# One-hot gates of a product-key expert layer: vl with 32 columns, TensorE in two halves of 64 rows

## The chip, the cores and the metric

The kernel runs on one core of a Trainium2 chip. Times are device microseconds of one execution. A core has TensorE (PE, with its weight loads as PEld), VectorE (DVE), ScalarE (ACT), GpSimd (POOL) and SyncE (SP), which issues the DMAs. Each has its own list of instructions, done in order; the lists meet at semaphores.

## The reference

A linear-attention block is followed by a product-key expert layer over 8192 tokens of 256 numbers. Only the expert layer is touched:

```python
q = batchnorm(x @ w_q)                        # 2 sides x 8 heads x 128
sim = einsum(q, keys)                         # 64 keys per side and head
sx, ix = top_k(sim[0], 8); sy, iy = top_k(sim[1], 8)
scores, pk = top_k(sx[:, None] + sy[None, :], 8)
indices = take(ix * 64 + iy, pk)              # 8 experts of 4096 per head, 64 per token
h = softmax(scores) * gelu(x . down_embed[indices])
out = sum(h * up_embed[indices])
```

## The kernel before

The kernel has three stages: the attention block, a `fold` that prepares the expert tables, and `experts`, from about 1418 us on. `experts` works on 64 subtiles of 128 tokens, one period of its loop each, and never gathers a row: for each subtile it computes the hidden value of all 4096 experts and multiplies it by a gate that is zero for those not chosen.

The 4096 experts are 128 (high part, on partitions) times 32 (low part). In period m the engines do this for a subtile m and prepare the following ones:

- TensorE, `weights(m, j)` (L1548 on), j = 0 to 7: the gates of 16 tokens, group j. Two tokens form a pair. The 128 rows of `uh` (one-hot of the high part, 128 columns) hold the 64 experts of the pair's first token and the 64 of its second. `vl` (one-hot of the low part times the softmax weight, in an upper and a lower f16 part) has 64 columns, 32 for each token, and zeros where row and token differ. A pair needs two matmuls of 64 columns (L1558), a group 16. They go to `ps_a`, two banks. It waits for the one-hots (s_oc) and for the gate before the last (s_g).
- TensorE, `hidden(m+1, j)` (L1542 to L1544): 24 matmuls of 128 columns into `ps_h`; `combine(m-1, j-1)` (L1568 to L1570): 12 of 256 columns into `ps_o`; `sims(m+4)` (L1518, L1521): the similarities in 14 steps, 7 per side, of 512 columns into `ps_s`, two banks; step 0 and step 7 have only three rows. `SIM_AT` lays the steps out over j. `turn(m+1)` (L1530) folds tokens into pairs, four matmuls into a bank `ps_t`, at j = 4.
- VectorE: `gate(m, j)` (L1687) multiplies the hidden values by the gates of group j as soon as s_a counts the group; gate 0 also waits until ScalarE has written all hidden values (s_gh). Between the gates stand the parts of the routing of subtile m+3: `largest` (L1608), `sums`, `indices` (L1619) straight from `ps_s`, `best`, `places`, `normal`, `marks`, of subtile m+2 `experts_of` (L1656), and the one-hots, a quarter of a subtile (one c) at a time: `high_hot` (L1674, 2048 elements a partition) and `low_hot` (L1677, L1679, L1680, 1024 each, with a drain behind the first). `finish` (L1694) adds the residual.
- ScalarE: `high(m, j)` (L1477) copies the gated values to f16 after gate j; `turned` (L1462) copies a quarter of the folded table, from `ps_t`; `gelu(m+1, j)` (L1468) reads `ps_h`; `pad` and `softmax_exp` serve the routing.
- GpSimd: `low(m, j)` (L1415) makes the rest for f16; each also waits for a one-hot of VectorE. `lookup`, `routed` and `decode` serve the routing.

Per step j the order on TensorE is `weights`, `turn` if it is due, `sims`, `hidden`, `combine`; on ScalarE `high`, `turned`, `gelu`. On VectorE the order is written out in `period`.

Of the kernel before, what the change touches and what calls it, by code (L numbers as in the profile page):

```python
# [25 lines left out]
ROUTE = EHI + 2 * ELO + PAIRS + 2 + CAND  # L26
# [831 lines left out]
def fold(nc, fw_q, gamma, beta, keys, up, c_route, cacc, stage, res):  # L858
# [3 lines left out]
    with ExitStack() as ctx:  # L862
# [225 lines left out]
        def _(dve):  # L1088
# [37 lines left out]
            nc.vector.tensor_copy(iotav[:], route[:, EHI:EHI + 2 * ELO])  # L1126
            nc.vector.tensor_copy(fold_f[:], route[:, EHI + 2 * ELO:EHI + 2 * ELO + PAIRS])
# [81 lines left out]
def experts(nc, x1_dram, x2t_dram, out, stage, res):  # L1209
# [10 lines left out]
    with ExitStack() as ctx:  # L1220
# [13 lines left out]
        held = sb("held", [P, 1])  # L1234
        held_p = sb("held_p", [P, 1])
# [18 lines left out]
        rt = sb("rt", [P, 4, FH * TOPK], f16)  # L1254
        rtp = sb("rtp", [P, 4, 2, FH * TOPK], f16)
# [18 lines left out]
        s_sim = sem("e_sim")  # L1274
# [22 lines left out]
        SIM_AT = (0, 0, 0, 0, 0, 0, 5, 10, SIM_STEPS)  # L1297
# [29 lines left out]
        def _(sp):  # L1327
            def load_xs(m, i):
                reach(sp, s_sim, m - 1)
                sp.dma_start(xs[i][:].rearrange("p a c t -> p (a c t)"),  # L1330
                             x2t_v[:, bass.ds(m, 1), :, :].rearrange("p m k t -> p (m k t)")).then_inc(s_xs[i], 16)
# [36 lines left out]
        def _(pool):  # L1368
# [76 lines left out]
        def _(act):  # L1445
# [10 lines left out]

            def turned(m, c):
                if c == 0:
                    act.wait_ge(s_tr, m + 1)
                reach(act, s_oc, NQ * (m - 1) + c + 1)  # L1460
                part = ps_t[:, 0:4 * PAIRS].rearrange("p (a b) -> p a b", a=4)[:, :, c * CP:(c + 1) * CP]
                nc.scalar.activation(rtt[c][:], inner(part, DUP), ACT.Copy).then_inc(s_rtt, 1)  # L1462
# [15 lines left out]

            for j in range(AG):
                gelu(0, 0, j)  # L1480
            softmax_exp(0)
            pad(0)
            softmax_exp(1)
            turned(0, 0)
            turned(0, 1)
            pad(1)
# [19 lines left out]
        def _(pe):  # L1506
            def sims(m, it, i, lo, hi):
# [3 lines left out]
                if lo == 0:  # L1511
                    pe.wait_ge(s_xs[i], it * 16 + 16)
                    reach(pe, s_simu, m)
                for step in range(lo, hi):
                    side, k = step // 7, step % 7
                    cols = slice(side * 512, (side + 1) * 512)
                    if k == 0:
                        last = nc.tensor.matmul(ps_s[:, cols], ones3[:], m_c[:, cols], start=True, stop=False)  # L1518
                    else:
                        c, (xpart, wpart) = (k - 1) // 3, ((0, 0), (0, 1), (1, 0))[(k - 1) % 3]  # L1520
                        last = nc.tensor.matmul(ps_s[:, cols], xs[i][:, xpart, c, :], m_w[:, wpart, c, cols], start=False,  # L1521
                                                stop=k == 6)
                if hi == SIM_STEPS:
                    last.then_inc(s_sim, 1)

            def turn(m):
                pe.wait_ge(s_rtp, m + 1)
                reach(pe, s_rtt, NQ * m)
                for q in range(4):
                    last = nc.tensor.matmul(ps_t[:, q * PAIRS:(q + 1) * PAIRS], rtp[:, q].rearrange("p b k -> p (b k)"), fold_f[:],  # L1530
# [16 lines left out]

            def weights(m, j):  # L1548

                c = j // 2  # L1550
                if j % 2 == 0:
                    pe.wait_ge(s_oc, NQ * m + c + 1)
                reach(pe, s_g, m * AG + j - 1)
                for n in range(8):
                    p = (j % 2) * 8 + n
                    to = ps_a[j % 2][:, :, n, :]
# [281 lines left out]
```

## Time and profile before

| | |
|---|---|
| median of three runs | 3624.07 us (3623.07 to 3626.49) |
| the profiled execution | 3624.16 us |
| its span, first to last instruction | 3622.3 us |
| stage `experts` within it | about 1418 to 3622 us |
| busy share: PE, DVE, ACT, POOL | 85%, 89%, 42%, 56% |
| mean granted TensorE clock | 0.926 |

Idle time of an engine is listed with what ended it ("<-DVE vl L1680": the end of that instruction on VectorE let it go). A granted clock of 1.00 is 2.4 GHz, 0.5 is 1.2 GHz. Durations include an instruction's latency; the distance of two starts tells how long it keeps its engine.

### The profile page before, as it was taken

To read this page: it belongs to the slowest core of one execution; us is meant where nothing else is said; L and a number is where in the kernel's file an instruction comes from. 1 tells how busy PE (TensorE), PEld (TensorE's weight loads), DVE (VectorE), ACT (ScalarE), POOL (GpSimd) and SP (SyncE) were. 2 spreads that over 40 slices of the span, in tenths; PEclk is the share of its full clock that TensorE was granted. 3 is DMA by queue.
4 is the path that set the end of the run, shared out by engine and by line. 5 is a ranking of instruction groups with operands and counts; after the bars stand their busy time and mean duration, and the time that the engine had idled before them with its cause. 6 is when DMAs were issued, how large, how long until landed. Compare 5 with 4: busy or idle time off the path is not lost.

```text
span 3622.3 us, 88015 instructions
## 1 busy us (share of the span) xinstructions
PE 3062.3 (85%) x31299; PEld 2222.9 (61%) x31299; DVE 3238.4 (89%) x8845; ACT 1533.8 (42%) x2229; POOL 2035.4 (56%) x2416
## 2 busy tenths in 40 slices
PE   5888888888888755789889889989988988988988
PEld 2333333333333344577778777777777777777777
DVE  5999999999999946999999999999999999999997
ACT  3233332333333122445545545545545544545544
POOL 3666666666666501555565565655665565565564
PEclk9999998999998966899999999999999999999999
DMA  3111111111111020000000000000000000000000
GB/s 106 30 44 38 32 32 43 35 43 38 32 33 41 29 89 11 10 18 17 12 17 17 14 14 17 14 14 17 16 13 17 15 13 17 17 12 17 17 11 15
DMA packets 87815, 94.30 MB, mean 26 GB/s; under 512 B 13376, under 2 KB 80864, under 8 KB 87104
## 3 DMA queue, kind: packets, MB, share of 16 engines
q1 hardware_dynamic: 87744, 93.39, 8.4%
q8 instruction: 40, 0.66, 0.1%
q14 instruction: 31, 0.25, 0.0%
HBM read 55.60 MB, written 25.17 MB: 22 GB/s over the span
## 4 chain that ended last, share of the span: by engine, by line
PE 31%; DVE 22%; issue 5%; DVEq 2%; POOL 0%; ACT 0%; POOLq 0%
PE ps_s L1521 4%; PE ps_a L1558 4%; DVE i L1619 4%; PE ps_o L1568 4%; PE ps_o L1569 4%; PE ps_o L1570 4%; PE ps_h L1544 3%; PE ps_h L1543 3%; DVE s L1608 3%; PE ps_h L1542 3%; DVE vl L1680 3%; DVE uh L1674 3%; DVE ecode L1656 2%; DVE vl L1677 2%; DVE stage L1687 2%
## 5 line engine op out<-in xcount | busy, mean ns | idle before, releaser
L1415 POOL TENSOR_TENSOR gp<-stage,gp 128x512 f16<-128x512 f32 x512 | 592.1, 1161 | 789.7 <-DVE vl L1680 410.2
L337 POOL TENSOR_TENSOR prod<-state,q_s 128x512 f32<-128x512 f32 x512 | 659.7, 1290 | 446.2 <-DVE state L632 443.1
L1544 PE MATMUL ps_h<-ext,down_t 128*128 128x128 f16 x4096 | 765.1, 228 | 0.0
L1543 PE MATMUL ps_h<-ext,down_t 128*128 128x128 f16 x4096 | 764.2, 228 | 0.0
L1542 PE MATMUL ps_h<-ext,down_t 128*128 128x128 f16 x4096 | 762.7, 227 | 0.4 <-ACT stage L1468 0.3
L1477 ACT ACTIVATE gp<-stage 128x512 f16<-128x512 f32 x512 | 322.5, 630 | 1008.8 <-DVE stage L1687 1007.6
L632 DVE TENSOR_TENSOR_SCAN state<-fb,carry,kv 128x512 f32<-128x512 f32 x512 | 650.6, 1273 | 19.6 <-POOL prod L337 19.6
L796 PE MATMUL o_ps<-prod,red 128*128 128x512 f32 x1024 | 570.4, 640 | 98.1 <-DVE og L569 95.5
L1568 PE MATMUL ps_o<-up_s,gp 128*128 128x256 f16 x2048 | 573.7, 280 | 3.7 <-POOL gp L1415 2.2
L1569 PE MATMUL ps_o<-up_s,gp 128*128 128x256 f16 x2048 | 571.5, 279 | 0.0
L1570 PE MATMUL ps_o<-up_s,gp 128*128 128x256 f16 x2048 | 569.3, 278 | 0.0
L1558 PE MATMUL ps_a<-vl,uh 128*128 128x64 f16 x8192 | 330.1, 195 | 229.4 <-DVE vl L1680 227.8
L1687 DVE SCALAR_TENSOR_TENSOR stage<-ps_a,scl,stage 128x512 f32<-128x512 f32 x512 | 380.2, 743 | 103.4 <-PE ps_a L1558 103.1
L1558 PEld LDWEIGHTS ps_a<-vl,uh 128*128 128x128 f16 x8192 | 301.3, 99 | 272.7 <-DVE vl L1680 144.6
L1543 PEld LDWEIGHTS ps_h<-ext,down_t 128*128 128x128 f16 x4096 | 419.2, 102 | 21.3
L1542 PEld LDWEIGHTS ps_h<-ext,down_t 128*128 128x128 f16 x4096 | 418.8, 102 | 21.9 <-issue 0.4
L1544 PEld LDWEIGHTS ps_h<-ext,down_t 128*128 128x128 f16 x4096 | 420.2, 103 | 0.0
L622 DVE TENSOR_TENSOR kv<-vb,k_s 128x512 f32<-128x512 f32 x512 | 350.4, 687 | 70.1 <-PE vb L788 46.7
L1468 ACT ACTIVATE stage<-ps_h,scl 128x512 f32<-128x512 f32 x512 | 347.0, 678 | 55.5 <-PE ps_h L1544 54.8
L1674 DVE TENSOR_TENSOR uh<-iota,rtt 128x2048 f16<-128x2048 f16 x256 | 344.8, 1347 | 0.0
L796 PEld LDWEIGHTS o_ps<-prod,red 128*128 128x128 f32 x1024 | 208.0, 207 | 174.2 <-DVE og L569 76.0
L788 PE MATMUL vb<-v_s,sel 96*128 96x512 bf16 x512 | 208.3, 407 | 81.7 <-DVE kv L622 77.3
(225 smaller groups left out, 5484.2 us busy)
## 6 DMA issues: line engine op xcount, KB each, us to landing
v_s<-v_p SPq DMA_DIRECT2D x192, 64.0 KB, 2.0
x_in<-in_L_attn_x SPq DMA_DIRECT2D x16, 512.0 KB, 3.9
x_res<-in_L_attn_x SPq DMA_DIRECT2D x16, 512.0 KB, 3.8
x2t_dram<-x2t SPq DMA_DIRECT2D x16, 512.0 KB, 3.0
x_dram<-x SPq DMA_DIRECT2D x16, 512.0 KB, 4.0
exs<-x2t_dram SPq DMA_DIRECT2D x64, 128.0 KB, 2.1
ext<-x2t_dram SPq DMA_DIRECT2D x64, 128.0 KB, 2.0
ex<-x_dram SPq DMA_DIRECT2D x64, 128.0 KB, 2.0
```

Source lines behind the costliest of these rows:

```text
L337: nc.gpsimd.tensor_tensor(prod[:, u % NPROD, :], state[:, u % NS, :], q_s[b][:, u // D, :], ALU.mult).then_inc(s_prod, 1)
L632: nc.vector.tensor_tensor_scan(state[:, u % NS, :], fb[:], kv[:, u % 2, :], carry[b][:, u:u + 1], ALU.mult, ALU.add).then_inc(s_scan, 1)
L796: nc.tensor.matmul(o_ps[:], red[:, u % D, :], prod[:, u % NPROD, :], start=u % D == 0, stop=u % D == D - 1).then_inc(s_red, 1)
L1415: nc.gpsimd.tensor_tensor(gp[i][:, 1, :, ts], gh[i][:, j], gp[i][:, 0, :, ts], ALU.subtract).then_inc(s_gl, 1)
L1542: nc.tensor.matmul(out_k, down_t[:, 0, c, l, :], xt[i][:, 0, c, :], start=c == 0, stop=False)
L1543: nc.tensor.matmul(out_k, down_t[:, 0, c, l, :], xt[i][:, 1, c, :], start=False, stop=False)
L1544: last = nc.tensor.matmul(out_k, down_t[:, 1, c, l, :], xt[i][:, 0, c, :], start=False, stop=c == EG - 1)
L1558: last = nc.tensor.matmul(to, uh[c][:, p, :], vl[c][:, part, p, :].rearrange("p (b l) -> p b l", l=ELO), start=part == 0, stop=part == 1)
L1568: nc.tensor.matmul(ps_o[:, 0:E], gp[i][:, 0, l, :], up_s[:, 0, l, :], start=l == 0, stop=False)
L1569: nc.tensor.matmul(ps_o[:, 0:E], gp[i][:, 0, l, :], up_s[:, 1, l, :], start=False, stop=False)
L1570: last = nc.tensor.matmul(ps_o[:, 0:E], gp[i][:, 1, l, :], up_s[:, 0, l, :], start=False, stop=l == ELO - 1)
L1674: nc.vector.tensor_tensor(split(uh[c][:]), whole(iota), along(c, 0, EHI), ALU.is_equal).then_inc(s_uh, 1)
```

## The change

`vl` has 32 columns: the one-hot of the low part no longer keeps zeros for the other token. `weights(m, j)` does a pair as two halves of the array: rows 0 to 63 hold the first token's experts, rows 64 to 127 the second's, each with its own weight load of 64 x 128 and a matmul of 32 columns. A call takes the first half (b = 0) of group j and, alternating with it, the second half (b = 1) of group j-1; the two write different banks, so `ps_a` has four. s_a counts a group when its second half is done, that is in the next call; a call behind the last loop ends the last group.

To free the banks `ps_s` has one bank instead of two and `ps_t` is gone. ScalarE copies each side of the similarities to SBUF (`similar`, tile `ss`) and the folded table too (`folded`, tile `rtf`); `turn` writes to `ps_s`. `largest` and `indices` read `ss`. The one-hots stand earlier in VectorE's list, `sims` is laid out over j = 0, 1, 5 and 6, `turn` is at j = 3, and the waits of GpSimd's `low` are adapted. The core of the diff:

```diff
-        vl = [sb(f"vl{c}", [P, 2, CP, 2 * ELO], f16) for c in range(NQ)]
+        vl = [sb(f"vl{c}", [P, 2, CP, ELO], f16) for c in range(NQ)]
-        ps_s = ps("ps_s", [P, SIMS])
+        ps_s = ps("ps_s", [P, 512])
-        ps_a = [ps(f"ps_a{i}", [P, 2, 8, ELO]) for i in range(2)]
-        ps_t = ps("ps_t", [P, 512])
+        ps_a = [ps(f"ps_a{i}", [P, 2, 8, ELO]) for i in range(4)]
-        SIM_AT = (0, 0, 0, 0, 0, 0, 5, 10, SIM_STEPS)
+        SIM_AT = (0, 4, 7, 7, 7, 7, 11, 14, SIM_STEPS)
...
             def low(m, i, j, left):
                 pool.wait_ge(s_gp, m * AG + j + 1)
-                if left > 1 or j < 5:
+                if left > 1 or j < 4:
                     if j % 2:
-                        pool.wait_ge(s_uh, NQ * m + (j + 1) // 2 + 2)
+                        pool.wait_ge(s_oc, NQ * m + j // 2 + 3)
                     else:
-                        pool.wait_ge(s_oc, NQ * m + j // 2 + 2)
+                        pool.wait_ge(s_uh, NQ * m + j // 2 + 3)
...
+            def similar(m, i, side):
+                act.wait_ge(s_simh, 2 * m + side + 1)
+                reach(act, s_simu, m - 1)
+                nc.scalar.activation(ss[i][:, side * 512:(side + 1) * 512], ps_s[:], ACT.Copy).then_inc(s_ss, 1)
+            def folded(m):
+                act.wait_ge(s_tr, m + 1)
+                nc.scalar.activation(rtf[:].rearrange("p a b -> p (a b)"), ps_s[:, 0:4 * PAIRS], ACT.Copy).then_inc(s_rtf, 1)
...
                 for j in range(AG):
                     high(m, i, j)
-                    if j in (0, 2):
-                        turned(m, 2 + j // 2)
+                    if j == 1:
+                        turned(m, 3)
+                    if left > 4 and j in (2, 7):
+                        similar(m + 4, i, j // 7)
                     if left > 1:
-                        if j in (4, 6):
-                            turned(m + 1, j // 2 - 2)
+                        if j == 3:
+                            folded(m + 1)
+                        if j in (3, 5, 7):
+                            turned(m + 1, j // 2 - 1)
                         gelu(m + 1, 1 - i, j)
...
             def sims(m, it, i, lo, hi):
                 if lo == 0:
                     pe.wait_ge(s_xs[i], it * 16 + 16)
-                    reach(pe, s_simu, m)
+                    reach(pe, s_ss, 2 * m)
                 for step in range(lo, hi):
+                    if step == 7:
+                        reach(pe, s_rtf, m - 2)
+                        pe.wait_ge(s_ss, 2 * m + 1)
...
+            def turn(m, taken):
                 pe.wait_ge(s_rtp, m + 1)
-                reach(pe, s_rtt, NQ * m)
+                pe.wait_ge(s_ss, taken)
...
+            def gate_row(j, n, b, part):
+                c, p = j // 2, j % 2 * 8 + n
+                rows = slice(b * FH * TOPK, (b + 1) * FH * TOPK)
+                return nc.tensor.matmul(ps_a[j % 4][:, b, n, :], uh[c][rows, p, :], vl[c][rows, part, p, :], start=part == 0,
+                                        stop=part == 1)
             def weights(m, j):
                 if j % 2 == 0:
-                    pe.wait_ge(s_oc, NQ * m + c + 1)
-                reach(pe, s_g, m * AG + j - 1)
+                    pe.wait_ge(s_oc, NQ * m + j // 2 + 1)
+                reach(pe, s_g, m * AG + j - 3)
+                before = j > 0 or not (isinstance(m, int) and m == 0)
+                reach(pe, s_half, m * AG + j)
                 for n in range(8):
                     for part in range(2):
+                        first_half = gate_row(j, n, 0, part)
+                        if before:
+                            last = gate_row((j - 1) % AG, n, 1, part)
+                first_half.then_inc(s_half, 1)
+                if before:
+                    last.then_inc(s_a, 1)
...
                 for j in range(AG):
                     weights(m, j)
-                    if left > 1 and j == 4:
-                        turn(m + 1)
+                    if left > 1 and j == 3:
+                        turn(m + 1, 2 * m + 9 if left > 4 else 2 * SUBTILES)
                     if left > 4:
                         sims(m + 4, *later(it, i, 4), SIM_AT[j], SIM_AT[j + 1])
...
             def period(m, it, i, first, left):   # VectorE, order after
                 gate 0, finish, largest(m + 3), high_hot(m, 2)
                 gate 1, sums, indices 0 to 8, low_hot(m, 2)
                 gate 2, experts_of(m + 2), indices 8 to 11, high_hot(m, 3)
                 gate 3, indices 11 to 16, low_hot(m, 3)
                 gate 4, best, high_hot(m + 1, 0)
                 gate 5, places, low_hot(m + 1, 0)
                 gate 6, normal, marks, high_hot(m + 1, 1)
                 gate 7, low_hot(m + 1, 1)
```

The last block tells VectorE's order after the change in words. In ScalarE's start `similar(0)` stands before the first `gelu`, `similar(1)` behind them, `folded(0)` and `similar(2)` before `softmax_exp(1)`, and `similar(3)` before `pad(1)`.

## Rows read from the trace of the kernel before

**Rows 1.** The page's first part: busy time, share of the span, instructions.

```profile
PE 3062.3 (85%) x31299; PEld 2222.9 (61%) x31299; DVE 3238.4 (89%) x8845; ACT 1533.8 (42%) x2229; POOL 2035.4 (56%) x2416
```
**Rows 2.** Stretches: length, busy us (instructions) per engine, clock, DMA share, GB/s.

```profile
1813.73:1846.10 32.37, 28.83 (x438) 25.12 (x436) 31.52 (x113) 17.01 (x25) 18.16 (x27) 1.00 0.05 16
2049.82:2083.78 33.96, 30.48 (x438) 26.42 (x436) 31.40 (x113) 17.23 (x25) 19.57 (x28) 0.95 0.05 15
2049.82:3301.94 1252.12, 1122.13 (x16062) 975.21 (x16060) 1160.34 (x4108) 636.84 (x925) 727.78 (x1000) 0.95 0.05 16
```
**Rows 3.** Timeline of VectorE in one period: start, us, instruction [idle before].

```profile
2049.15 0.75 DVE L1687 SCALAR_TENSOR_TENSOR stage<-ps_a,scl,stage 128x512 f32<-128x512 f32 x1 [1.56 <-PE ps_a L1558]
2049.82 0.48 DVE L1694 SCALAR_TENSOR_TENSOR ey<-ps_o,scl,ex 128x256 f32<-128x256 f32 x1
...
2052.33 0.67 DVE L1677 TENSOR_TENSOR vl<-iotav,rtt 128x1024 f16<-128x1024 f16 x1
...
2053.69 0.68 DVE L1680 TENSOR_TENSOR vl<-vl,rtt 128x1024 f16<-128x1024 f16 x1
2054.29 0.74 DVE L1687 SCALAR_TENSOR_TENSOR stage<-ps_a,scl,stage 128x512 f32<-128x512 f32 x1
...
2057.37 1.21 DVE L1674 TENSOR_TENSOR uh<-iota,rtt 128x2048 f16<-128x2048 f16 x1
2058.51 0.74 DVE L1687 SCALAR_TENSOR_TENSOR stage<-ps_a,scl,stage 128x512 f32<-128x512 f32 x1
...
2074.03 0.74 DVE L1687 SCALAR_TENSOR_TENSOR stage<-ps_a,scl,stage 128x512 f32<-128x512 f32 x1
...
2075.40 0.68 DVE L1677 TENSOR_TENSOR vl<-iotav,rtt 128x1024 f16<-128x1024 f16 x1
...
2077.73 0.75 DVE L1687 SCALAR_TENSOR_TENSOR stage<-ps_a,scl,stage 128x512 f32<-128x512 f32 x1 [0.28 <-PE ps_a L1558]
...
2080.46 1.22 DVE L1674 TENSOR_TENSOR uh<-iota,rtt 128x2048 f16<-128x2048 f16 x1
```
**Rows 4.** Timeline of TensorE in the same period.

```profile
2048.40 0.63 PE L1558 MATMUL ps_a<-vl,uh 128*128 128x64 f16 x16
2048.86 0.22 PE L1542 MATMUL ps_h<-ext,down_t 128*128 128x128 f16 x1
...
2050.20 0.63 PE L1558 MATMUL ps_a<-vl,uh 128*128 128x64 f16 x16
...
2056.25 0.27 PE L1568 MATMUL ps_o<-up_s,gp 128*128 128x256 f16 x1
...
2057.56 0.63 PE L1558 MATMUL ps_a<-vl,uh 128*128 128x64 f16 x16
...
2063.37 0.64 PE L1558 MATMUL ps_a<-vl,uh 128*128 128x64 f16 x16 [2.53 <-DVE vl L1680]
...
2068.26 0.63 PE L1558 MATMUL ps_a<-vl,uh 128*128 128x64 f16 x16
2068.82 0.38 PE L1518 MATMUL ps_s<-m_c,ones 3*128 3x512 bf16 x1
2069.13 1.04 PE L1521 MATMUL ps_s<-m_w,exs 128*128 128x512 f16 x4
2070.01 0.22 PE L1542 MATMUL ps_h<-ext,down_t 128*128 128x128 f16 x1
```
**Rows 5.** Timeline of ScalarE in the same period; then `gelu` and `turned` grouped over 2000:2500.

```profile
2055.07 0.63 ACT L1477 ACTIVATE gp<-stage 128x512 f16<-128x512 f32 x1 [3.01 <-DVE stage L1687]
2055.61 0.67 ACT L1468 ACTIVATE stage<-ps_h,scl 128x512 f32<-128x512 f32 x1
...
L1468 ACT ACTIVATE stage<-ps_h,scl 128x512 f32<-128x512 f32 x118 | 80.0, 678 | 11.2 <-PE ps_h L1544 11.0
L1462 ACT ACTIVATE rtt<-ps_t 128x1024 f16<-128x1024 f32 x60 | 60.3, 1005 | 0.0
```
**Rows 6.** GpSimd's `low`, grouped over 2000:2500: busy us, mean ns | idle before.

```profile
L1415 POOL TENSOR_TENSOR gp<-stage,gp 128x512 f16<-128x512 f32 x119 | 137.2, 1158 | 186.4 <-DVE vl L1680 95.5 <-DVE uh L1674 86.3 <-issue 4.7
```

More of the change, by code:

```diff
@@ L25 @@
 AG = P // 16
-ROUTE = EHI + 2 * ELO + PAIRS + 2 + CAND
+ROUTE = EHI + ELO + PAIRS + 2 + CAND
 XSCALE = 1024.0
@@ L1254, in experts @@
         rt = sb("rt", [P, 4, FH * TOPK], f16)
+        ss = [sb(f"ss{i}", [P, SIMS]) for i in range(2)]
+        rtf = sb("rtf", [P, 4, PAIRS], f16)
         rtp = sb("rtp", [P, 4, 2, FH * TOPK], f16)
@@ L1477, in high @@
                 nc.scalar.activation(gp[i][:, 0, :, ts], gh[i][:, j], ACT.Copy).then_inc(s_gp, 1)
+            for side in range(2):
+                similar(0, 0, side)
             for j in range(AG):
                 gelu(0, 0, j)
+            for side in range(2):
+                similar(1, 1, side)
             softmax_exp(0)
             pad(0)
+            folded(0)
+            for side in range(2):
+                similar(2, 0, side)
             softmax_exp(1)
@@ L1485, in _ @@
             turned(0, 1)
+            turned(0, 2)
+            for side in range(2):
+                similar(3, 1, side)
             pad(1)
@@ L1546, in hidden, with weights_end @@
                 last.then_inc(s_h, 1)
+            def gate_row(j, n, b, part):
[3 more added lines that the diff above has]
+                                        stop=part == 1)
             def weights(m, j):
-                c = j // 2
                 if j % 2 == 0:
-                    pe.wait_ge(s_oc, NQ * m + c + 1)
-                reach(pe, s_g, m * AG + j - 1)
+                    pe.wait_ge(s_oc, NQ * m + j // 2 + 1)
+                reach(pe, s_g, m * AG + j - 3)
+                before = j > 0 or not (isinstance(m, int) and m == 0)
+                reach(pe, s_half, m * AG + j)
                 for n in range(8):
-                    p = (j % 2) * 8 + n
-                    to = ps_a[j % 2][:, :, n, :]
                     for part in range(2):
-                        last = nc.tensor.matmul(to, uh[c][:, p, :], vl[c][:, part, p, :].rearrange("p (b l) -> p b l", l=ELO),
-                                                start=part == 0, stop=part == 1)
+                        first_half = gate_row(j, n, 0, part)
[4 more added lines that the diff above has]
+                    last.then_inc(s_a, 1)
+            def weights_end():
+                pe.wait_ge(s_half, SUBTILES * AG)
+                for n in range(8):
+                    for part in range(2):
+                        last = gate_row(AG - 1, n, 1, part)
                 last.then_inc(s_a, 1)
@@ L1577, in _ @@
             sims(1, 0, 1, 0, SIM_STEPS)
-            turn(0)
+            turn(0, 4)
+            pe.wait_ge(s_rtf, 1)
             sims(2, 1, 0, 0, SIM_STEPS)
@@ L1709, in _ @@
             high_hot(0, 1)
+            low_hot(0, 1)
             def period(m, it, i, first, left):
@@ L1715, in period @@
                 if left > 3:
-                    largest(m + 3)
-                low_hot(m, 1)
+                    largest(m + 3, 1 - i)
+                high_hot(m, 2)
                 gate(m, i, 1)
                 if left > 3:
-                    indices(m + 3, 0, 8)
                     sums(m + 3)
-                high_hot(m, 2)
+                    indices(m + 3, 1 - i, 0, 8)
+                low_hot(m, 2)
                 gate(m, i, 2)
@@ L1726, in period @@
                 if left > 3:
-                    indices(m + 3, 8, 11)
-                low_hot(m, 2)
+                    indices(m + 3, 1 - i, 8, 11)
+                high_hot(m, 3)
                 gate(m, i, 3)
                 if left > 3:
-                    indices(m + 3, 11, QG)
-                high_hot(m, 3)
+                    indices(m + 3, 1 - i, 11, QG)
+                low_hot(m, 3)
                 gate(m, i, 4)
@@ L1735, in period @@
                     best(m + 3)
-                low_hot(m, 3)
+                if left > 1:
+                    high_hot(m + 1, 0)
                 gate(m, i, 5)
@@ L1740, in period @@
                 if left > 1:
-                    high_hot(m + 1, 0)
+                    low_hot(m + 1, 0)
                 gate(m, i, 6)
@@ L1744, in period @@
                     normal(m + 3)
-                if left > 1:
-                    low_hot(m + 1, 0)
-                gate(m, i, 7)
-                if left > 3:
                     marks(m + 3)
@@ L1751, in period @@
                     high_hot(m + 1, 1)
+                gate(m, i, 7)
+                if left > 1:
+                    low_hot(m + 1, 1)
             passes(dve, period)
@@ L1779, in build @@
             sb("iota", [P, EHI], f16),
-            sb("iotav", [P, 2 * ELO], f16),
+            sb("iotav", [P, ELO], f16),
             sb("iotac", [P, CAND], f16),
```

58 lines of the change are left out of this document (30 added, 28 removed).

## The prediction

> **What bounds the kernel now.** I read the summary first [rows 1]: VectorE 89% busy, TensorE 85%, so neither is simply the bound and a stage has to be looked at. The table by stretches [rows 2] gives the expert stage. It repeats one period per subtile of 128 tokens: 33.96 us from one `finish` on VectorE to the next when the granted clock averages 0.95 (a part at 1.2 GHz, the rest at 2.4), and 32.37 us when it stays at 1.00. Over the long stretch, 1252.12 us for 37 periods, the mean is 33.84. So one fall of the clock costs 33.96 - 32.37 = 1.6 us of a period. VectorE is busy for about 31.4 of it. The timelines then show how the two engines lean on each other: VectorE waits for TensorE only before gate 0, 1.56 us, and gate 7, 0.28 [rows 3], while TensorE stands for 2.53 us before `weights` of group 4, waiting for a one-hot (`vl`, L1680) [rows 4]. Full-clock work of TensorE in a period, from [rows 4]: eight `weights` at 0.46 (2048.40 to 2048.86), eight `hidden` at 1.34 (2048.86 to 2050.20), eight `combine` at 1.31 (2056.25 to 2057.56), fourteen similarity matmuls at about 0.22 with 0.2 more for each of two three-row ones, 3.4, and the fold (four of 64 columns), 0.12: 28.4 us. VectorE has the longer list, so a cut there should pay, if nothing else closes.
>
> **The change part by part.** *Halved `vl`.* Twelve VectorE instructions a period go from 1024 to 512 elements. From [rows 3] one takes 0.60 (2053.69 to 2054.29), and a `uh` of 2048 takes 1.14, so 0.06 is fixed and 512 elements take 0.33. A `low_hot` falls from 1.96 (2052.33 to 2054.29) by 3 x 0.27 to 1.15: 3.2 us a period off VectorE. `MAX8` and `FIND_INDEX8` now read SBUF copies; no row shows both sources for the same size, so I take nothing, with 0.3 us a period either way.
>
> *Two halves of 64 rows.* A `weights` group becomes 32 matmuls of 32 columns with 32 weight loads instead of 16 of 64 columns. Call its time w. The trace has no f16 matmul on 64 rows. Now a load and a matmul together take 0.46/16 = 29 ns. If the halves run wholly side by side, w stays 0.46; if a matmul of a half takes as long as one does now, w is 0.92. The only matmul on few rows among full ones is the three-row one: the last `weights` matmul before it ends its slot at 2068.26 + 0.46 = 2068.72, it starts at 2068.82, and keeps the next for 0.31 instead of 0.22 [rows 4]. So a change of rows costs about 0.1 on entering and 0.1 on leaving; each group may pay that, so 0 to 0.2 more: w lies between 0.46 and 1.12. I take 0.69, half way between full overlap and none, and no change of rows, as 64 rows is nearer to 128 than 3 is. The Trainium skill (TensorEngine Tiling (Array Packing), Key Properties) says that changing the tiling mode drains TensorE, which the 0.1 us at the three-row matmul agrees with; by it w would be 0.89 and the forecast some 60 us higher. The Trainium skill (TensorE: Matmul & The Clock Gate, Part 3) says that matmuls on different row groups start about 4 ns apart; no run here shows that, and by it w would be 0.46 and the forecast some 70 us lower.
>
> *Second half a step late.* Group j is complete, and s_a counts it, only at the end of `weights` j+1. So each gate moves one TensorE step later.
>
> *One similarity bank and ScalarE copies.* `ps_s` shrinks to one bank, shared by side 0, side 1 and the fold, and ScalarE empties it in between. ScalarE adds two copies of 128x512 and one of 128x256 a period. It is busy for 17.2 of 34 us [rows 2], so its load is hidden. Its order is not. In period m `similar(m+4, 0)` stands behind `high(m, 2)`, which waits for gate 2, which waits for the end of `weights(m, 3)`; and TensorE's very next instruction, `turn(m+1)`, waits for that copy. In the same way `similar(m+4, 1)` stands behind `high(m, 7)`, which waits for gate 7, which waits for the end of `weights(m+1, 0)`; and the next instruction of TensorE, step 0 of the similarities, waits for it. Behind each wait the whole TensorE queue stands: `hidden`, `combine` and the next `weights`. The shortest such wait, with VectorE idle at the gate: 0.29 from the last issue of `weights` to the gate (2048.40 + 0.46 to 2049.15), 0.78 from gate to `high` (2054.29 to 2055.07), 0.54 for `high`, a copy of 0.68 as for `gelu` of the same shape [rows 3 to 5], 0.05 for the semaphore (a gate of 0.74 from 2054.29 lets `high` start at 2055.07): 2.34 us, twice a period. Before, both banks and the fold's own bank gave these waits no place.
>
> *What else moves.* `turned` reads SBUF and is due earlier; `gelu(m+1, 7)`, for which gate 0 waits, is now behind `similar` and `turned`: 0.78 + 0.54 + 0.68 + 1.00 + 0.68 = 3.7 us after gate 7 [rows 5], less than the 4.75 + w below, so hidden; were the similarities not there, it would be the next to wait for. POOL's last `low` waits for `low_hot(m+1, 1)` and ends 0.67 + 1.15 + 1.16 = 3.0 us after gate 7 [rows 3, 6]; TensorE wants it behind gate 0, at the earliest 4.75 us after gate 7, so hidden. SP's load of `exs` waits for the same event as before under another name: nothing.
>
> **The sum.** With these orders a closed chain goes round once a period. Gate 2 to `turn`: 0.78 + 0.54 + 0.68 + 0.05 = 2.05. From there TensorE up to gate 6: fold 0.12, four times `hidden` and `combine` 4 x 2.65, similarities of four steps with a three-row one 1.07 and of three 0.66, four w, 0.29: 12.74 + 4w. VectorE from gate 6 to gate 7 in the new order: gate and `normal` 1.37 (2074.03 to 2075.40), `marks` 2.06 (2077.73 to 2080.46 less a gate of 0.67), a `uh` 1.14: 4.57. Gate 7 to the similarities 2.05, four steps 1.07, `hidden` 1.34, w, 0.29: 4.75 + w to gate 0. VectorE from gate 0 to gate 2: 3.18 (2049.15 to 2052.33), `uh` 1.14, gate with indices and sums 3.08 (2054.29 to 2057.37), `low_hot` 1.15: 8.55 [rows 3, 4]. Together 32.66 + 5w at full clock: 35.0 for w = 0.46, 36.1 for 0.69, 38.3 for 1.12. Now the clock: the standstill of 2.53 us is followed by a part at 1.2 GHz in nearly every period (mean 0.95) and that costs 1.6. The new standstills are at least 2.34; the one before `turn` is longer, since VectorE's 8.55 from gate 0 outlasts TensorE's way from there, 6.0 + 2w: 0.29 + 8.55 + 2.05 - 7.4 = 3.5 for w = 0.69. Behind both TensorE is on the chain. So I take a fall at each: 36.1 + 3.2 = 39.3 us a period.
>
> **How the numbers follow.** Sixty of the 64 periods have similarities to compute; each gains 39.3 - 33.84 = 5.5 us, 330 together. In the start `softmax_exp(1)` now comes behind two sides of similarities, 2 x 1.5 at full clock, and their copies, 2 x 0.68: some 4 us; the last four periods, without these waits, pay about 0.2 x 8 each less what VectorE saves: 2 at most. Against the profiled execution's 3624.16 us (the median of the runs, 3624.07, is the same): 3624 + 330 + 6 = 3960 us.
>
> **The rivals.** *A, the halves gain nothing.* w is 0.92 to 1.12, by changes of rows: 37.3 to 38.3 plus 3.2: 4030 to 4090 us. For it: a load and a matmul take 29 ns now whatever is on the rows, and the three-row rows; against: no row has two halves that could overlap. *B, the clock falls once or not at all*, as 2.34 us is less than 2.53, and in some periods the wait of today brings no fall ((33.96 - 33.84) x 37 / 1.6, about 3 of 37): 36.1 to 37.7, 3770 to 3865 us (3800 with w = 0.46 and one fall). *C, faster:* the 3.2 us of VectorE come through: if TensorE reached `turn` and step 0 at least 2.4 us after their copies, it would not stand there, and the period were the larger of VectorE's 32.4 - 3.2 = 29.2 and TensorE's 28.4 + 8 x 0.23 = 30.2: 3624 - 62 x 3.6, about 3400 us. It decides only if the copies hang on a gate one step earlier than the list says; the written order speaks against it. *D, the change of `vl` and the waits cancel*, within 0.2%: the period would have to be 33.7 to 34.0, below the smallest chain of 35.0.
>
> Chances: forecast 0.50, A 0.20, B 0.23, C 0.05, D 0.02. So faster 0.05, same 0.02, slower 0.93 (0.2%, 7 us, is about what a measurement here tells from no change). The range takes w from 0.46 with one fall to 1.12 with two: 3790 to 4090.
>
> **What would show it.** Right: in a period TensorE idles before the fold's matmuls and before the three-row matmul of step 0, both put down to ScalarE's copy of `ps_s`, 2.3 us or more each; VectorE waits at gates 3 to 6 and 0 for `ps_a`; `vl` at some 0.35 us; clock near 0.91 with two falls a period. Wrong: no idle there (C); `weights` groups of another length than 0.7 (read w off their starts); a single fall or none (B); `turn` waiting for something else than the copy.

## The result and the profile after

The changed kernel takes 3997.77 us (median, 3994.07 to 4001.79) against 3625.28 us of the kernel before, run beside it: a ratio of 1.1032, with a 95% interval of 1.1018 to 1.1046. The execution in the profile took 3999.6 us, its span is 3997.8 us. So the change costs some 372 us; 336 were forecast.

The page's first part, as [rows 1]: busy time, share of the span, instructions.

```profile
PE 3222.7 (81%) x39491; PEld 2275.9 (57%) x39491; DVE 3049.6 (76%) x8845; ACT 1623.8 (41%) x2421; POOL 1963.5 (49%) x2416
```

VectorE is busy for 189 us less than in [rows 1], as the change wants, and its share fell from 89% to 76%: the time is not in the sum of its work. The table by stretches, as [rows 2], for one period and for 43:

```profile
2087.16:2127.81 40.65, 33.52 (x564) 27.52 (x563) 28.27 (x113) 18.60 (x28) 18.53 (x27) 0.88 0.05 15
2087.16:3800.34 1713.18, 1416.14 (x24168) 1175.72 (x24167) 1223.14 (x4775) 799.73 (x1204) 796.90 (x1161) 0.89 0.05 15
```

A period is 1713.18 / 43 = 39.84 us, where [rows 2] have 33.84; VectorE is busy for 28.4 of it instead of 31.4, TensorE for 32.9 in place of 30.3, at a mean granted clock of 0.89 in place of 0.95. Both engines have more idle time than before. What ended it, summed over 2000 to 2500 us (12.5 periods; engine and line that waited, what released it, us in total, times, longest):

```profile
DVE stage L1735 <- PE ps_a L1582: 128.7, 67, 4.8
...
PE ps_s L1560 <- ACT ss L1466: 60.7, 13, 4.9
...
PE ps_s L1548 <- ACT ss L1466: 26.3, 13, 2.0
```

Once a period TensorE stands before the fold of `turn` (L1560), 60.7 / 13 = 4.7 us, and once before step 0 of the similarities (L1548), 2.0 us, and both times ScalarE's copy `similar` (L1466) lets it go. VectorE waits for about 10 us a period at the gates (L1735) for `ps_a`. Neither of the first two is in the trace of before. The order around the longer one, in the timelines of VectorE, ScalarE, GpSimd and TensorE (start, us, instruction, idle before):

```profile
2086.49 0.75 DVE L1735 SCALAR_TENSOR_TENSOR stage<-ps_a,scl,stage 128x512 f32<-128x512 f32 x1 [3.74 <-PE ps_a L1582]
...
2092.05 1.42 DVE L62 TENSOR_TENSOR cand<-s 128x32 f32<-128x32 f32 x1
...
2095.23 0.40 DVE L1725 TENSOR_TENSOR vl<-iotav,rtt 128x512 f16<-128x512 f16 x1
2095.71 0.43 DVE L1727 TENSOR_TENSOR vl<-vl,rtt 128x512 f16<-128x512 f16 x1
2096.05 0.42 DVE L1728 TENSOR_TENSOR vl<-vl,rtt 128x512 f16<-128x512 f16 x1
2096.39 0.74 DVE L1735 SCALAR_TENSOR_TENSOR stage<-ps_a,scl,stage 128x512 f32<-128x512 f32 x1
...
2104.45 0.75 DVE L1735 SCALAR_TENSOR_TENSOR stage<-ps_a,scl,stage 128x512 f32<-128x512 f32 x1 [4.21 <-PE ps_a L1582]
```

```profile
2097.16 0.63 ACT L1490 ACTIVATE gp<-stage 128x512 f16<-128x512 f32 x1 [3.51 <-DVE stage L1735]
2097.70 0.58 ACT L1466 ACTIVATE ss<-ps_s 128x512 f32<-128x512 f32 x1
```

```profile
2092.00 1.42 POOL L1390 TENSOR_TENSOR ohc<-oh,code 128x640 f32<-128x640 f16 x1
```

```profile
2089.88 0.27 PE L1616 MATMUL ps_o<-up_s,gp 128*128 128x256 f16 x1
2090.09 0.56 PE L1582 MATMUL ps_a<-vl,uh 64*128 64x32 f16 x32
2090.59 0.23 PE L1572 MATMUL ps_h<-ext,down_t 128*128 128x128 f16 x1
...
2093.34 0.57 PE L1582 MATMUL ps_a<-vl,uh 64*128 64x32 f16 x32
2098.33 0.40 PE L1560 MATMUL ps_s<-fold_f,rtp 128*128 128x64 f16 x4 [4.42 <-ACT ss L1466]
...
2123.20 0.39 PE L1548 MATMUL ps_s<-m_c,ones 3*128 3x512 bf16 x1 [2.02 <-ACT ss L1466]
```

Read it as a chain: gate 2 at 2096.39, `high` at 2097.16, the copy at 2097.70, the fold at 2098.33. The copy reads `ps_s`, which TensorE filled in step 1; it comes so late only because it stands behind `high(m, 2)`. TensorE's last work before the fold, the `weights` at 2093.34, completes the group of gate 2. The group of gate 3 is completed by the `weights` that stand behind the fold in TensorE's list, so VectorE is idle for 4.21 us before gate 3 (2104.45). Each engine waits for the other in turn. Gate 2 itself has no idle time before it: from gate 0 to gate 2 VectorE works all the time, so its own work there is a link of the chain too.

### The profile page after: what moved, and what is told of

The parts are those of the page before. It is cut to its first block, busy times and chain, and to the rows that moved or that the text cites. A ratio compares the mean times of both kernels' runs of the same rounds, so it can differ in the third digit from the quotient of the medians.

```text
span 3997.8 us, 105161 instructions
## 1 busy us (share of the span) xinstructions
PE 3222.7 (81%) x39491; PEld 2275.9 (57%) x39491; DVE 3049.6 (76%) x8845; ACT 1623.8 (41%) x2421; POOL 1963.5 (49%) x2416
## 4 chain that ended last, share of the span: by engine, by line
PE 41%; DVE 15%; issue 4%; ACT 2%; DVEq 1%; ACTq 0%; POOL 0%; POOLq 0%
PE ps_h L1572 6%; PE ps_h L1574 5%; PE ps_h L1573 5%; PE ps_a L1582 5%; PE ps_o L1614 5%; PE ps_o L1615 5%; PE ps_o L1616 5%; PE ps_s L1551 4%; DVE stage L1735 3%; DVE i L1667 3%; DVE s L1656 2%; DVE cand L62 2%; ACT ss L1466 2%; DVE uh L1722 1%; PE ps_s L1548 1%
## 5 line engine op out<-in xcount | busy, mean ns | idle before, releaser
L1735 DVE SCALAR_TENSOR_TENSOR stage<-ps_a,scl,stage 128x512 f32<-128x512 f32 x512 | 383.5, 749 | 659.7 <-PE ps_a L1582 653.0
L1572 PE MATMUL ps_h<-ext,down_t 128*128 128x128 f16 x4096 | 828.3, 238 | 9.9 <-ACT stage L1481 9.9
L1574 PE MATMUL ps_h<-ext,down_t 128*128 128x128 f16 x4096 | 828.3, 238 | 0.0
L1573 PE MATMUL ps_h<-ext,down_t 128*128 128x128 f16 x4096 | 828.1, 238 | 0.0
L1614 PE MATMUL ps_o<-up_s,gp 128*128 128x256 f16 x2048 | 582.4, 284 | 5.0 <-DVE ey L1742 3.7
L1615 PE MATMUL ps_o<-up_s,gp 128*128 128x256 f16 x2048 | 580.7, 284 | 0.0
L1616 PE MATMUL ps_o<-up_s,gp 128*128 128x256 f16 x2048 | 578.6, 283 | 0.0
L1572 PEld LDWEIGHTS ps_h<-ext,down_t 128*128 128x128 f16 x4096 | 442.5, 108 | 51.6 <-ACT stage L1481 10.9
L1573 PEld LDWEIGHTS ps_h<-ext,down_t 128*128 128x128 f16 x4096 | 442.8, 108 | 33.8 <-issue 9.5
L1574 PEld LDWEIGHTS ps_h<-ext,down_t 128*128 128x128 f16 x4096 | 444.1, 108 | 0.0
L1481 ACT ACTIVATE stage<-ps_h,scl 128x512 f32<-128x512 f32 x512 | 344.9, 674 | 5.1 <-PE ps_h L1574 4.3
L1582 PEld LDWEIGHTS ps_a<-vl,uh 64*128 64x128 f16 x16384 | 242.7, 93 | 142.8 <-issue 123.2
L1582 PE MATMUL ps_a<-vl,uh 64*128 64x32 f16 x16384 | 297.0, 175 | 31.5 <-DVE vl L1728 15.6
L1722 DVE TENSOR_TENSOR uh<-iota,rtt 128x2048 f16<-128x2048 f16 x256 | 313.2, 1223 | 0.0
L1475 ACT ACTIVATE rtt<-rtf 128x1024 f16<-128x1024 f16 x256 | 267.3, 1045 | 6.7
```

The lines of the kernel that those rows point to most:

```text
L1572: nc.tensor.matmul(out_k, down_t[:, 0, c, l, :], xt[i][:, 0, c, :], start=c == 0, stop=False)
L1573: nc.tensor.matmul(out_k, down_t[:, 0, c, l, :], xt[i][:, 1, c, :], start=False, stop=False)
L1574: last = nc.tensor.matmul(out_k, down_t[:, 1, c, l, :], xt[i][:, 0, c, :], start=False, stop=c == EG - 1)
L1582: return nc.tensor.matmul(ps_a[j % 4][:, b, n, :], uh[c][rows, p, :], vl[c][rows, part, p, :], start=part == 0, stop=part == 1)
L1614: nc.tensor.matmul(ps_o[:, 0:E], gp[i][:, 0, l, :], up_s[:, 0, l, :], start=l == 0, stop=False)
L1615: nc.tensor.matmul(ps_o[:, 0:E], gp[i][:, 0, l, :], up_s[:, 1, l, :], start=False, stop=False)
```

## The experiments

### The copies ahead of `high`

Only ScalarE's order is changed: the two copies of a period stand before the `high` that waits for the gate.

```diff
                 for j in range(AG):
+                    if left > 4 and j in (2, 7):
+                        similar(m + 4, i, j // 7)
                     high(m, i, j)
                     if j == 1:
                         turned(m, 3)
-                    if left > 4 and j in (2, 7):
-                        similar(m + 4, i, j // 7)
```

> The changed kernel with one edit: ScalarE does the two copies of the similarities before `high` of their step instead of behind it, so they hang on a gate one step earlier. Theory (the two standstills of TensorE, before the fold and before step 0 of the similarities, and the clock falls behind them, are the loss): both standstills shrink to under 1 us, the granted clock of the expert stage is back near 1.00, the period falls from 39.9 to about 32 us, the time to 3480 to 3560 us, below the kernel before. Rival (the halves themselves cost it: twice the matmuls and weight loads, a change of rows at each group): the period stays above 38 us, the time above 3880 us.

Measured: 3564.11 us (3560.47 to 3567.99), a ratio to before of 0.983 (0.9813 to 0.9846). Its waits and its stretch from 2000 to 2500 us, each in the columns used above:

```profile
DVE stage L1735 <- PE ps_a L1582: 21.0, 34, 1.6
...
PE ps_s L1560 <- ACT ss L1466: 10.6, 15, 0.7
```

```profile
2000.00:2500.00 500.00, 460.05 (x8620) 380.17 (x8618) 462.51 (x1705) 288.37 (x433) 294.24 (x419) 1.00 0.06 19
```

The order of two instructions on an engine that is busy for 41% is worth 434 us, more than the whole loss. The wait before the fold falls from 4.7 to 0.7 us, the one of step 0 for the copy is gone, the clock stays at 1.00. VectorE is now at 92% and TensorE too. The time lies 4 us above the range expected. Not in the expectation is that VectorE's instructions become longer: a `uh` of 2048 elements takes 1433 ns on average here and 1213 in the changed kernel (1341 before the change), 4 x 0.22 = 0.9 us a period.

### One of the two copies ahead

The same for side 0 alone (`j == 2`); the copy of side 1 stays behind `high(m, 7)`.

```diff
                 for j in range(AG):
+                    if left > 4 and j == 2:
+                        similar(m + 4, i, j // 7)
                     high(m, i, j)
                     if j == 1:
                         turned(m, 3)
-                    if left > 4 and j in (2, 7):
+                    if left > 4 and j == 7:
                         similar(m + 4, i, j // 7)
```

> The changed kernel with only the copy of side 0 (the one before the fold) done before `high`; the copy of side 1 stays behind `high`. It parts the two standstills. Theory (each is a link of its own): the wait before the fold shrinks to under 1 us, the one before step 0 stays at about 2 us or more with one fall of the clock; TensorE's own round, 28.4 + 8 x 0.14 for the changes of rows + 2.05 + 0.29 = 31.9, plus 1.6 for the clock gives 33.5 us a period, 3590 to 3650 us. Rival (one cause; removing either frees the chain): as with both copies moved, 3564 us within 15.

Measured: 3713.18 us, 63 above the upper end expected. This is a single execution, as is every run here that has no range; the four of the changed kernel lie within 8 us. Its waits over the same 500 us:

```profile
PE ps_s L1550 <- ACT ss L1466: 28.3, 14, 2.0
...
PE ps_h L1574 <- ACT stage L1481: 18.3, 28, 0.8
...
PEld ps_s L1562 <- ACT ss L1466: 9.8, 14, 0.8
```

The wait before step 0 is still 28.3 / 14 = 2.0 us while the one before the fold (here of its weight load, L1562) went to 9.8 / 14 = 0.7: two separate links, each with its own price (285 us came back with the first, and another 149 with both copies moved). What the expectation left out: TensorE now also waits for `gelu` to empty `ps_h`, 18.3 / 14 = 1.3 us a period. `gelu` stands behind `high`, so it too hangs on a gate; the run with both copies moved has the same wait (L1572 for L1481, 20.5 us in its 500).

### The second half in its own step

The halves are kept, with their own weight loads and their different banks, but both belong to the same group, which is complete, and counted, in its own step. To fit, half b of group j writes bank b of `ps_a[j % 2]` and leaves half of each bank unused.

```diff
-        ps_a = [ps(f"ps_a{i}", [P, 2, 8, ELO]) for i in range(4)]
+        ps_a = [ps(f"ps_a{i}", [P, 2, 8, 2 * ELO]) for i in range(2)]
...
-                return nc.tensor.matmul(ps_a[j % 4][:, b, n, :], uh[c][rows, p, :], vl[c][rows, part, p, :], start=part == 0,
+                return nc.tensor.matmul(ps_a[j % 2][:, b, n, 0:ELO], uh[c][rows, p, :], vl[c][rows, part, p, :], start=part == 0,
...
-                reach(pe, s_g, m * AG + j - 3)
-                before = j > 0 or not (isinstance(m, int) and m == 0)
-                reach(pe, s_half, m * AG + j)
+                reach(pe, s_g, m * AG + j - 1)
                 for n in range(8):
                     for part in range(2):
-                        first_half = gate_row(j, n, 0, part)
-                        if before:
-                            last = gate_row((j - 1) % AG, n, 1, part)
-                first_half.then_inc(s_half, 1)
-                if before:
-                    last.then_inc(s_a, 1)
...
+                        for b in range(2):
+                            last = gate_row(j, n, b, part)
                 last.then_inc(s_a, 1)
...
```

> The changed kernel with both halves of a group done in the same step (the two halves of a group in different banks, two groups in turn), so that s_a counts a group one step earlier; ScalarE's copies stay behind `high`. Theory (the late second half is what puts gate 2 and gate 7 in TensorE's way): the waits before the fold and before step 0 shrink to under 1 us, period 32 to 32.5 us, time 3510 to 3570 us, with a `weights` group as long as in the changed kernel (0.60 us from slot to slot). Rival (the single similarity bank is enough to cost it, whatever the gates do): standstills of 2 us or more stay, time above 3800 us.

Measured: 3564.66 us (3557.64 to 3578.29), a ratio of 0.984 (0.9814 to 0.9867). With the copies where the change puts them, gates that come one step earlier save as much as moving the copies. So the chain has two parts that are both needed: the copy behind the gate, and the gate a step late. The waits are not all gone, though less than 1 us was expected before the fold:

```profile
PE ps_s L1559 <- ACT ss L1465: 28.1, 15, 2.4
DVE stage L1721 <- PE ps_a L1581: 24.3, 27, 3.0
```

28.1 / 15 = 1.9 us a period before the fold (here L1559), and the clock is 0.97 in this stage.

### TensorE kept at work through its waits

The changed kernel with matmuls put in where TensorE stands, 16 before `turn` and 8 before the `sims` of step 0, each of 512 columns, into banks of `ps_a` whose content was used and is not yet needed; nobody reads them.

```diff
+            def warm(bank, n):
+                for k in range(n):
+                    nc.tensor.matmul(ps_a[bank][:].rearrange("p b n l -> p (b n l)"), up_s[:, 0, 0, 0:P],
+                                     up_s[:, 0, 0:2, :].rearrange("p a b -> p (a b)"), start=True, stop=True)
...
                     weights(m, j)
+                    if left > 4 and j == 3:
+                        reach(pe, s_g, m * AG + 1)
+                        warm(0, 16)
+                    if left > 4 and j == 0 and not first:
+                        reach(pe, s_g, m * AG - 2)
+                        warm(1, 8)
```

> The changed kernel with matmuls of 512 columns that nobody reads before the two standstills (16 before the fold, 8 before step 0 of the similarities, into a bank of `ps_a` whose gate is done), so that TensorE is busy while it would wait. They change no result. Theory (the standstills cost once as waits and a second time by the clock): the granted clock of the stage rises from 0.88 to 0.97 or more, the chain stays, so the period falls by 2.5 to 3.5 us to about 37 us and the time to 3790 to 3850 us. Rival (TensorE is not on the chain behind the standstills): the time stays within 20 us of the changed kernel's 3998 or rises by the added matmuls.

Measured: 3796.25 us. One period of it, from `finish` to `finish` on VectorE:

```profile
2038.66:2075.04 36.38, 34.90 (x590) 26.91 (x588) 29.22 (x112) 18.61 (x28) 18.49 (x27) 1.00 0.06 17
```

And what is left of its wait before the fold, over 2000 to 2500 us:

```profile
PE ps_s L1565 <- ACT ss L1466: 18.0, 14, 1.3
```

TensorE still waits 1.3 us for the copy behind the 16 matmuls, so they hold nothing up. The clock stays at 1.00 and a period falls from 39.84 to 36.38: the clock costs 3.46 us a period, with the order on every engine left as it was. The kernel before pays for its clock too, 33.84 - 32.37 = 1.5 us a period [rows 2]. So of the loss of 6.0 us a period 3.46 - 1.5 = 2.0 are the clock and 36.38 - 32.37 = 4.0 the waits, net of what else the change saves and adds.

### The halves one after the other

All 16 matmuls of the second half of group j-1, then all 16 of the first half of group j, instead of alternating. Matmuls, weight loads, banks and waits are the same, but s_a now counts a group after the first 16 matmuls of the call.

```diff
+                if before:
+                    for n in range(8):
+                        for part in range(2):
+                            last = gate_row((j - 1) % AG, n, 1, part)
                 for n in range(8):
                     for part in range(2):
                         first_half = gate_row(j, n, 0, part)
-                        if before:
-                            last = gate_row((j - 1) % AG, n, 1, part)
```

> The changed kernel with the halves one after the other (16 matmuls of the second half of group j-1, then 16 of the first half of group j) instead of alternating. Theory (alternating halves overlap in the array, so 32 take 0.40 us): without alternation a matmul takes as long as one of the kernel before, 25 to 29 ns, a group 0.8 to 0.92 us, five of them on the chain of a period: 2 us more, time 4080 to 4130 us. Rival (no overlap: the short matmuls just issue every 13 ns): group and time as in the changed kernel, 3998 us within 10.

Measured: 4069.27 us, 71 more than the changed kernel. One `weights` of its TensorE timeline and what follows, in a stretch at clock 1.00 as the one of the changed kernel above, then the gate that this `weights` lets go:

```profile
2006.04 0.88 PE L1582 MATMUL ps_a<-vl,uh 64*128 64x32 f16 x32
...
2006.86 0.23 PE L1572 MATMUL ps_h<-ext,down_t 128*128 128x128 f16 x1
```

```profile
2006.64 0.75 DVE L1737 SCALAR_TENSOR_TENSOR stage<-ps_a,scl,stage 128x512 f32<-128x512 f32 x1 [1.12 <-PE ps_a L1582]
```

32 matmuls take 0.88 us here and 0.56 when the halves alternate. One of them takes 0.173 us from start to end, so on average one starts every (0.88 - 0.173) / 31 = 22.8 ns here, and every 12.5 ns when they alternate. The single starts in the two traces show how: alternating, the matmuls of the two halves start in pairs, 3 to 4 ns apart, and the next pair comes 25 ns after the last (2090.176 and 2090.179, 2090.201 and 2090.204 in the changed kernel); on the same half one starts every 25 ns (2006.133, 2006.158, 2006.183), and only at the seam between the two blocks do a few of both halves overlap. So the alternating halves do run side by side.

The time is 11 us short of the range expected. The expectation let each of five groups on the chain cost at least 0.4 us more. One costs 0.32 (0.88 against 0.56), and a gate opens 0.60 us after the first matmul of its `weights` here (2006.04 to 2006.64), where the changed kernel has 0.63 (2107.07 to 2107.70), since the half that it waits for is now done first. The group behind which a gate opens therefore costs the chain nothing. The mean clock over 2000 to 2500 us is also higher, 0.91 against 0.88; no run parts the two.

### `sums` behind `indices`

On VectorE the change also moved `sums` ahead of `indices(m+3)` in the stretch between gate 1 and gate 2. Here it stands behind.

```diff
                 gate(m, i, 1)
                 if left > 3:
-                    sums(m + 3)
+                    dve.drain()
                     indices(m + 3, 1 - i, 0, 8)
+                    sums(m + 3)
```

> The changed kernel with VectorE's `sums` behind the first eight `indices` again, as in the kernel before, instead of ahead of them, where one of its instructions takes 1.41 us (0.18 before) while GpSimd's `lookup` runs. Nothing else is changed. Theory (VectorE's way from gate 0 to gate 2 is a link of the closed chain): it shortens by 1.0 to 1.3 us, the wait before the fold by as much, period 38.7 us, time 3915 to 3945 us. Rival (VectorE idles anyway, 77% busy, so its instructions cost nothing): time as the changed kernel's 3998 within 10 us.

Measured: 3899.79 us, 98 us less than the changed kernel, and 15 below the range expected. The group of one of its instructions (L62, count | busy us, mean ns | idle before), first of the changed kernel, then of this one, and then this one's wait before the fold:

```profile
L62 DVE TENSOR_TENSOR cand<-s 128x32 f32<-128x32 f32 x13 | 18.4, 1414 | 0.0
```

```profile
L62 DVE TENSOR_TENSOR cand<-s 128x32 f32<-128x32 f32 x13 | 2.4, 184 | 0.0
...
PE ps_s L1560 <- ACT ss L1466: 44.6, 13, 3.5
```

An addition of 32 elements a partition takes 1414 ns when it stands in the one place and 184 in the other, the same as before the change (178). With its neighbour L61 (548 ns and 226) that is 1.6 us a period, and the gain is 98 / 60 = 1.6. In the timeline above it starts at 2092.05, 0.05 after GpSimd's `lookup` (2092.00, 1.42 us), and ends with it. The Trainium skill (SBUF — State Buffer, SBUF: two separate sides) says that VectorE and GpSimd share a pair of ports as an exclusive lock, which the one that starts first holds for its whole instruction, and that a VectorE instruction with two inputs in SBUF is held by a GpSimd one that reads SBUF; this pair of rows agrees with it.

### Both orders, and all three

The copies ahead of `high` and `sums` behind `indices`, without and with the second half in its own step; the edits are those shown above.

> Both copies before `high`, and `sums` behind the first eight `indices`. Theory (with the standstills gone VectorE is the bound, 92% busy, and its 1.41 us beside `lookup` counts in full): 1.0 to 1.3 us a period off the 32.6 of the moved copies alone, time 3480 to 3505 us. Rival (TensorE's round with its changes of rows bounds by then): no gain, 3564 within 10.

Measured: 3474.18 us (3472.1 to 3477.83), a ratio of 0.9585 (0.9569 to 0.9601): 90 us less than with the copies alone.

> Both halves of a group in the same step, both copies before `high`, `sums` late. Theory: VectorE bounds, the standstills are gone with room to spare, clock at 1.00: as the kernel with copies and sums moved, or up to 0.7 us a period better, 3440 to 3505 us. Rival (two banks for a group leave TensorE one gate less ahead and it waits for VectorE): 3510 us or more.

Measured: 3409.0 us (3406.5 to 3413.79), a ratio of 0.9411 (0.9396 to 0.9427), faster than both kernels. One period, and the 39 after it:

```profile
2028.68:2058.88 30.20, 30.18 (x597) 25.34 (x597) 28.72 (x112) 18.61 (x29) 18.80 (x28) 1.00 0.07 20
2058.88:3235.00 1176.12, 1153.27 (x21921) 963.17 (x21920) 1120.42 (x4336) 726.34 (x1095) 735.10 (x1055) 1.00 0.07 20
```

TensorE is busy for 30.18 of 30.20 us at clock 1.00; no wait for a copy or a gate is left on it that matters. VectorE's only wait at a gate, over 2000 to 2500 us, is for another engine:

```profile
DVE stage L1721 <- ACT stage L1480: 8.4, 16, 0.5
```

That is gate 0 waiting 0.5 us a period for ScalarE's last `gelu`, the wait that the prediction named as the next in line. Both kernels do better than expected, by 6 and by 31 us. The two cures complete each other at the fold: moving the copies alone left 0.7 us a period before it, the second half in its own step alone 1.9, and together 0.2 us in 500 are left there. In time they don't add up, since either one opens the same ring: 434 and 433 us alone, and 589 for both with the 90 of `sums` in it.

Left open: whether 128-row weights with a single similarity bank would do without the halves, and what the new order of the one-hots and of `sims` is worth by itself. No run has the one without the other, so how the 216 us that the last kernel gains on the one before divide among `vl`, the halves and the order isn't shown.

## Why the prediction was right, point by point

**Direction and mechanism.** Two standstills of TensorE a period behind ScalarE's copies, at the places named, were forecast and are there. Taking the copies from behind `high` takes the whole loss away, so this is shown and not only argued.

**The chain, link by link**, in the period from gate 0 at 2086.49 to the next at 2127.14. Some of its stretches (length, busy times, clock):

```profile
2096.39:2098.33 1.94, 0.00 (x0) 0.00 (x1) 1.94 (x3) 1.17 (x3) 1.15 (x1) 0.76 0.00 0
2098.33:2104.45 6.12, 6.12 (x75) 5.06 (x76) 1.91 (x9) 0.53 (x1) 4.93 (x10) 0.52 0.00 0
...
2121.24:2127.14 5.90, 3.94 (x61) 3.04 (x62) 1.84 (x4) 3.43 (x6) 2.86 (x3) 0.79 0.01 3
```

| link | forecast | measured |
|---|---|---|
| gate 0 to gate 2 | 8.55 | 9.90 |
| gate 2 to `turn` | 2.05 | 1.94 |
| `turn` to gate 6 | 15.5, and 1.6 for the clock | 17.49 |
| gate 6 to gate 7 | 4.57 | 5.42 |
| gate 7 to gate 0 | 5.44, and 1.6 for the clock | 5.90 |
| period | 39.3 | 40.65 (mean 39.84) |

*Gate 0 to gate 2* was mis-sized by 1.35. The sum moved `sums` at its old duration and did not ask what GpSimd does at the new place; the experiment on `sums` puts 1.6 us a period there. *Gate 6 to gate 7* was taken as VectorE's own 4.57; gate 7 waited 0.90 us for TensorE, which stood inside the `weights` before it, 0.69 us between two matmuls, for nothing that the profile shows ("issue"). The rows for this stretch, and for such pauses over 2000 to 2500 us:

```profile
2115.82:2121.24 5.42, 4.67 (x80) 4.00 (x78) 4.20 (x7) 3.29 (x5) 1.33 (x2) 1.00 0.20 51
```

```profile
PE ps_a L1582 <- issue: 2.7, 5, 0.8
```

The clock is 1.00 there, and the pause comes in fewer than half of the periods; what causes it isn't shown. The period of the table has one, and is longer than the mean. *Gate 7 to gate 0* was shorter than forecast: less of it is at half clock (0.79 on average). So the closeness of the whole is in part luck: two links came out longer by 1.35 and 0.85, another shorter by 1.14.

**The time w of a `weights` group.** Taken at 0.69, with no change of rows and half an overlap. The last `combine` before the group starts at 2089.88 and keeps its engine for 1.31 / 12 = 0.11 [rows 4], so the slot begins at 2089.99; the group's first matmul starts at 2090.09 and the next `hidden` at 2090.59. So w is 0.60: 0.10 on entering, 32 matmuls at 12.5 ns, 0.40, and 0.10 on leaving. By the prediction's own sign, a group of another length than 0.7, this term was wrong. Both guesses failed and nearly cancelled, which is luck: the overlap is full, and the change of rows is paid at every group, at the 0.1 us that the three-row matmul of [rows 4] showed. It should have been taken from that row. So the halves make a group longer, 0.46 before and 0.60 after. Full overlap by itself saves only 0.06: 16 pairs at 25 ns are 0.40, and 16 matmuls of 64 columns on all rows, one every 29 ns [rows 4], were 0.46. The Trainium skill (TensorEngine Tiling (Array Packing), Key Properties) says that changing the tiling mode drains TensorE, without a price; the trace agrees, with 0.2 us a group. The Trainium skill (TensorE: Matmul & The Clock Gate, Part 3) says that matmuls on different row groups run concurrently, with some 4 ns between their starts; the 3 to 4 ns inside a pair agree with that. What did not follow from it is the prediction's w of 0.46, as the changes of rows come on top.

**The standstills.** Both forecasts were counted from the last issue; the trace counts from the recorded end of the last matmul, 0.17 us later. Before the fold it has 4.42, so 4.6 by that count, against 3.5; the excess answers to VectorE's 1.35 between gates 0 and 2. Before step 0 it has 2.02, so 2.2, against 2.34. The copy keeps `turn` waiting for less than the 0.68 assumed: 2098.33 - 2097.70 = 0.63, with the semaphore.

**The clock.** Two falls of 1.6 us, 3.2 a period, were forecast; 3.46 is the difference to the kernel that works through the waits. The mean granted clock is 0.89, forecast 0.91. The 6.12 us behind the fold are at 0.52, so at 1.2 GHz nearly throughout, after 4.42 us without a matmul; the stretches behind them, from gate 3 up to gate 7, are at 1.00.

**VectorE's gain** came as forecast, a `vl` keeps the engine for 2096.05 - 2095.71 = 0.34 us (0.33) and a `low_hot` for 2096.39 - 2095.23 = 1.16 (1.15). Only the `low_hot` between gates 1 and 2 lies on the chain, 0.8 of the 3.2 us a period; the other three end in VectorE's waits at the gates.

**The start.** `normal(1)` on VectorE, 1452.41 us before, is at 1466.06 now; 2.4 us of the 13.65 lie ahead of the stage, so 11 instead of 4:

```profile
1445.42 0.22 DVE L1692 TENSOR_REDUCE rs<-ex 128x8 f32<-128x64 f32 x1 [8.60 <-ACT ex L1453]
...
1466.06 0.22 DVE L1692 TENSOR_REDUCE rs<-ex 128x8 f32<-128x64 f32 x1 [5.26 <-ACT ex L1453]
```

The step missed that `softmax_exp(0)` too stands behind `similar(1)` on ScalarE: `normal(0)` is already 8.5 us later (1445.42; 1436.90 before).

**The account.** 60 periods times (39.84 - 33.84) = 360, the start 11, ahead of the stage 2.4: 373 of the 375.4 us between the two profiled executions (3999.6 - 3624.16).

**The rivals.** *A* (the halves gain nothing): its w of 0.92 or more is not there, and put one after the other they cost another 71 us; but its title holds for TensorE, as 0.60 is more than 0.46. *B* (the clock falls once or not at all): no, though the kernel that keeps TensorE at work gives the time that it named (3770 to 3865 forecast, 3796.25 measured): its sum fits a kernel without falls, and its condition was not met. *C* (faster): not as written; but its condition, the copies hanging on a gate one step earlier, was the right one to name. Its time was not: with the condition alone the kernel takes 3564 us, as `gelu`, `sums` and the longer instructions of VectorE come up. Its 30.2 us a period and about 3400 us are what the last experiment has, 30.20 and 3409, after two more edits. *D*: no.

## What to carry to other kernels

When a buffer is given up and another engine empties the one that is left, the copy belongs ahead of whatever its engine waits for: look for the wait that stands in front of it in that engine's list, not at the engine's load. Two delays that cost little by themselves, a copy behind a gate and a gate one step late, can close a ring through three engines; follow the ring round once and sum it. An instruction that is moved takes on the price of its new neighbours on the other engines, so look in the timeline for what runs beside the new place.

## What the runs showed of the hardware

- Matmuls with their own weight load of 64 rows and with 32 columns start every 25 ns on the same half; alternating halves start in pairs, 3 to 4 ns apart, with 25 ns from pair to pair (0.88 and 0.56 us for 32). On all rows with 64 columns it is 29 ns.
- A group on 64 rows among full ones pays 0.10 us on entering and 0.10 on leaving, as the three-row matmuls do: 0.20 of the 0.32 us that the overlap saves, and more than halving the columns gave (0.06).
- An addition of 32 f32 elements on VectorE takes 184 ns alone and 1414 beside GpSimd's `lookup`, with which it ends.
- Waits of 4.4 and 2.0 us on TensorE cost 3.46 us a period on top of themselves, by the granted clock (0.89 against 1.00 with unread matmuls in their place).
